# Reordering the opening stage of a fused attention and mixture-of-experts kernel on 8 cores

**Profile.** One profiled execution on the slowest core, in us unless ns is written; L12 is line 12 of the kernel. 1 busy time (PEld: TensorE's weight loads), 2 busy tenths in 40 slices (PEclk: granted clock), 3 DMA queues, 4 the chain that ended last, 5 costly groups with the idle time before them and its releaser, 6 DMA issues.

```text
span 175.3 us, 2625 instructions; the slowest of 8 cores (169.4 to 175.3 us)
## 1 busy us (share of the span) xinstructions
PE 156.3 (89%) x897; PEld 129.1 (74%) x897; DVE 111.1 (63%) x253; ACT 73.8 (42%) x169; POOL 70.4 (40%) x67
## 2 busy tenths in 40 slices
PE   7776998988999999999999999979999999989710
PEld 2663857767888998887888798758888888777510
DVE  5553737899987734445495779989622317546574
ACT  2047531255333465573433525554444493047000
POOL 7125505465229442229165244839755610000000
PEclk9996579999999999999999999999999996999965
DMA  5989999300000000000000000000000000000000
GB/s 172 159 138 345 264 194 364 153 2 0 4 0 0 0 6 0 0 0 6 0 0 0 0 4 0 0 2 0 4 0 0 0 2 4 0 0 0 0 2 30
DMA packets 3277, 8.12 MB, mean 46 GB/s; under 512 B 768, under 2 KB 1024, under 8 KB 3264
## 3 DMA queue, kind: packets, MB, share of 16 engines
q1 hardware_dynamic: 3264, 7.96, 17.3%
HBM read 7.82 MB, written 0.13 MB: 45 GB/s over the span
## 4 chain that ended last, share of the span: by engine, by line
PE 70%; DVE 12%; DMA 7%; issue 4%; ACT 3%; SPq 2%; DVEq 0%; ACTq 0%
DMA keys<-in_keys 7%; PE ps L861 5%; PE ps L727 5%; PE ps L728 5%; PE ps L852 4%; PE ps L749 4%; PE ps L759 4%; PE ps L751 4%; PE ps L750 4%; PE ps L752 4%; PE ps L772 3%; PE ps L773 3%; PE ps L775 3%; PE ps L815 3%; PE ps L788 3%
## 5 line engine op out<-in xcount | busy, mean ns | idle before, releaser
L311 POOL TENSOR_TENSOR probs_lo<-probs,probs_hi 128x512 fp32r<-128x512 f32 (+3 forms) x40 | 47.2, 1182 | 60.1 <-ACT probs_hi L422 55.8
L528 DVE TENSOR_TENSOR prob_sums<-prob_sums,probs 128x512 f32<-128x512 f32 (+3 forms) x36 | 35.2, 978 | 12.9 <-ACT probs L418 11.4
L418 ACT ACTIVATE probs<-ps 128x512 f32<-128x512 f32 (+3 forms) x40 | 21.4, 535 | 51.8 <-PE ps L759 47.9
L488 DVE TENSOR_REDUCE part_max<-ps 128x1 f32<-128x512 f32 x24 | 15.6, 686 | 17.4 <-PE ps L728 17.3
L422 ACT ACTIVATE probs_hi<-ps 128x512 fp32r<-128x512 f32 (+3 forms) x40 | 21.2, 530 | 0.0
L727 PE MATMUL ps<-xt_hi,a_hi 128*128 128x512 f32 x40 | 17.1, 428 | 3.6 <-ACT a_hi L346 2.5
L728 PE MATMUL ps<-pos_hi,q_hi_lo 128*128 128x512 f32 x40 | 16.7, 417 | 0.0
L749 PE MATMUL ps<-a_hi,xt_hi 128*128 128x512 f32 (+3 forms) x40 | 16.2, 406 | 0.0
L772 PE MATMUL ps<-probs_hi,xr_hi 128*128 128x512 f32 (+3 forms) x40 | 15.8, 395 | 0.2 <-issue 0.2
L759 PE MATMUL ps<-q_hi_max,pos_lo 68*128 68x512 f32 (+3 forms) x40 | 15.8, 394 | 0.0
L485 DVE CUSTOM_DVE_ANT_0 ps<-ps,mask 128x512 f32<-128x512 f32 x16 | 10.9, 711 | 7.5 <-PE ps L728 7.3
(11 more groups left out here) (167 smaller groups left out, 307.2 us busy)
## 6 DMA issues: line engine op xcount, KB each, us to landing
keys<-in_keys SPq DMA_DIRECT2D x4, 512.0 KB, 11.3
w_ffn<-in_ew SPq DMA_DIRECT2D x2, 768.0 KB, 15.2
x_rows<-in_x_rows SPq DMA_DIRECT2D x4, 256.0 KB, 10.8
rows<-in_rows SPq DMA_DIRECT2D x1, 579.5 KB, 13.8
query_side<-in_query_side SPq DMA_DIRECT2D x1, 512.0 KB, 3.9
w_ffn<-in_aw SPq DMA_DIRECT2D x2, 256.0 KB, 12.8
wq_rest<-in_wq_rest SPq DMA_DIRECT2D x1, 256.0 KB, 4.4
wk<-in_wk SPq DMA_DIRECT2D x1, 256.0 KB, 6.2
```

The source lines that it names most:

```text
L311: pool.tensor_tensor(dst, src, high, ALU.subtract).then_inc(S[signal], 1)
L418: act.activation(probs[:, n % PROB_BUFS, cols_of], scores[:, n % SCORE_BANKS, cols_of], ACT.Exp, scale=D ** -0.5).then_inc(S["probs_ready" ...
L528: dve.tensor_tensor(sums, sums, new, ALU.add).then_inc(S["sums_added"], 1)
```

**Starting point.**

- time, median of 2: 176.14 us
- the profiled execution: 176.96 us; span of its slowest core (5) 175.3 us
- spans of cores 0 to 7: 170.9, 172.9, 171.3, 171.2, 169.4, 175.3, 173.8, 170.8 us
- mean granted clock of cores 0 to 7: 0.977, 0.956, 0.969, 0.969, 0.977, 0.940, 0.949, 0.968
- busy on core 5: TensorE 156.3 us (89%), VectorE 111.1, ScalarE 73.8, GpSimd 70.4
- granted clock, 14.5 to 18.5 and 18.5 to 22.5 us: core 5: 0.50, 0.50; core 6: 0.70, 0.50; core 1: 0.59, 0.83; the others 1.00
- TensorE busy, core 5: 28.48 of the 30 us from 30 to 60, 39.86 of the 40 us from 60 to 100

**Reference program.**

```python
x = L0_attn_x                               # 1 x 2048 x 128, float32
# attention, 8 heads of 64, causal, position table added to q and k
q, k, v = split(x @ Wqkv.T); q = q + pe; k = k + pe
probs = softmax(where(causal, q @ k.T / 8, -inf))
x = layernorm(x + concat_heads(probs @ v) @ Wo.T)
# feed-forward: dense branch, 6 experts with top-2 choice, four rotations, a gate
xn = layernorm(x) * ln_g + ln_b
abel = gelu(xn @ aw1 + ab1) @ aw2 + ab2
nonabel = moe(xn) @ expm(g0) @ expm(g1) @ expm(g2) @ expm(g3)
gate = sigmoid([abel, nonabel] @ gc_w + gc_b)
x = layernorm(x + x + abel * (1 - gate) + nonabel * gate)
```

**Change tried.** ScalarE: the load of the constants is issued from ScalarE's queue as its first instruction (before, it was the fifth of SyncE's); the first half's query rows and a_hi banks are rounded ahead of the first keys, and the second half's query rows ahead of the first x rows and the second keys. VectorE: the mask is made ahead of the first queries. TensorE: the two banks of the second half's side stand behind unit 1 and unit 2. The keys and the rows of x lie in memory with each quarter contiguous.

```diff
+SIDE_BEHIND = {1: 0, 2: 1}
@@ sync
-                sp.dma_start(keys[:, c], ins["keys"][:, c])...
+                sp.dma_start(keys[:, c], ins["keys"][c])...
-                sp.dma_start(x_rows[:, key_tiles(c)], ins["x_rows"][:, key_tiles(c)])...
+                sp.dma_start(x_rows[:, key_tiles(c)], ins["x_rows"][c])...
             load(wk[:], "wk", "loaded_wk")
             load_chunk(0)
-            load(consts[:], "consts", "loaded_masks")
             load(gens[:], "gens", "loaded_gens")
@@ scalar
-            keys_high(0)
+            act.dma_start(consts[:], ins["consts"]).then_inc(S["loaded_masks"], 16)
             low_rows_high(0)
             scores_side_high(0)
+            keys_high(0)
+            queries_high(1)
+            low_rows_high(1)
             rows_high(0)
             keys_high(1)
-            queries_high(1)
-            low_rows_high(1)
             scores_side_high(1)
@@ vector
+            dve.wait_ge(S["keys_counted"], 1)
+            dve.wait_ge(S["loaded_masks"], 16)
+            dve.tensor_scalar(mask[:], key_index[:], last_key, NEG, ALU.is_gt, ALU.mult)...
             dve.wait_ge(S["loaded_query"], 16)
             queries(0)
             ...
             queries_low(0)
-
-            dve.wait_ge(S["keys_counted"], 1)
-            dve.wait_ge(S["loaded_masks"], 16)
-            dve.tensor_scalar(mask[:], key_index[:], last_key, NEG, ALU.is_gt, ALU.mult)...
             queries(1)
@@ tensor
-            def project_scores_side(t):
-                for h in range(H):
+            def project_scores_side(t, banks=range(2)):
+                for h in range(HB * banks[0], HB * (banks[-1] + 1)):
 ...
             for u in range(UNIT0[1]):
                 unit_scores(u)
-            project_scores_side(1)
+                if u in SIDE_BEHIND:
+                    project_scores_side(1, [SIDE_BEHIND[u]])
             turn_maxima(0)
@@ inputs
-        "keys": np.stack([x.T..., table...], axis=2), "x_rows": x.reshape(NK, P, E).transpose(1, 0, 2),
+        "keys": np.stack([x.T..., table...], axis=2).transpose(1, 0, 2, 3),
+        "x_rows": x.reshape(NQ, QT, P, E).transpose(0, 2, 1, 3),
```

More of the change, by code:

```diff
@@ L258, in load_chunk @@
             def load_chunk(c):
-                sp.dma_start(keys[:, c], ins["keys"][:, c]).then_inc(S[f"loaded_keys_{c}"], 16)
+                sp.dma_start(keys[:, c], ins["keys"][c]).then_inc(S[f"loaded_keys_{c}"], 16)
             def load_rows(c):
-                sp.dma_start(x_rows[:, key_tiles(c)], ins["x_rows"][:, key_tiles(c)]).then_inc(S[f"loaded_rows_{c}"], 16)
+                sp.dma_start(x_rows[:, key_tiles(c)], ins["x_rows"][c]).then_inc(S[f"loaded_rows_{c}"], 16)
             load(query_side[:], "query_side", "loaded_query")
@@ L563, in dense @@
                 dve.tensor_tensor(abel[:, t, :], dense_ps(t), rows[:, ROW_AB2:ROW_AB2 + P], ALU.add).then_inc(S["abel_ready"], 1)
+            dve.wait_ge(S["keys_counted"], 1)
+            dve.wait_ge(S["loaded_masks"], 16)
+            dve.tensor_scalar(mask[:], key_index[:], last_key, NEG, ALU.is_gt, ALU.mult).then_inc(S["masks_made"], 1)
             dve.wait_ge(S["loaded_query"], 16)
@@ L569, in _ @@
             queries_low(0)
-            dve.wait_ge(S["keys_counted"], 1)
-            dve.wait_ge(S["loaded_masks"], 16)
-            dve.tensor_scalar(mask[:], key_index[:], last_key, NEG, ALU.is_gt, ALU.mult).then_inc(S["masks_made"], 1)
             queries(1)
@@ L1028 @@
         "wo": a["attn_Wo"].reshape(E, H, D).transpose(2, 1, 0),
-        "keys": np.stack([x.T.reshape(P, NQ, CH), table.reshape(P, NQ, CH)], axis=2), "x_rows": x.reshape(NK, P, E).transpose(1, 0, 2),
+        "keys": np.stack([x.T.reshape(P, NQ, CH), table.reshape(P, NQ, CH)], axis=2).transpose(1, 0, 2, 3),
+        "x_rows": x.reshape(NQ, QT, P, E).transpose(0, 2, 1, 3),
         "gens": a["gens"].transpose(1, 0, 2), "gate_w": a["gate_w"],
```

**Outcome.** Run time went up by 2.0%.

| | before | after |
|---|---|---|
| time, median of all runs | 177.0 us (10 runs, 175.02 to 178.23) | 180.1 us (11 runs, 178.51 to 194.75) |
| ratio after / before | | 1.0199, 95% interval 1.0128 to 1.0271 |
| the profiled execution | 176.96 us, slowest span 175.3 us (core 5) | 181.14 us, slowest span 179.4 us (core 0) |
| spans of cores 0 to 7 | 170.9 to 175.3 us (table ahead) | 179.4, 173.2, 175.7, 173.3, 176.4, 171.9, 173.6, 175.9 us |

The kernel is about 2% slower.

What follows compares the result with a forecast made beforehand. TensorE was taken as busy nearly throughout from about 25 us, so head savings reach the end: 4.1 us plus about 1 us on core 5, 3.7 to 4.6 us off the slowest core, from 176.1 to 172.4 us (170.4 to 175.2).

Steps and rivals of the forecast that it cites:

- the sum: Whole kernel: 4.1 us earlier on core 5 plus about 1 us for the first piece; slowest core then near 170.7 us.
- the start of the units: Head, TensorE on core 5: first unit follows the 1.1 us of key rounding, at about 12.5 instead of 14.5 us.
- said to end near 17.1: Head, core 5: units end near 17.1 us, with one projection bank behind unit 1 and one behind unit 2.
- the last maximum, the small casts and the transposition follow near 18.4: Behind the units on core 5: these three are done near 18.4 us, 4.1 us earlier than before.
- I expect the full clock to stay: Head, TensorE: the gap shrinks to some 0.5 us, so the clock stays full; first piece gains about 1 us.
- The likelier bad case: Head: some core still loses its clock in a gap before the last unit, leaving 174 to 175 us; no separate chance.
- as was foreseen: Head, a core like 4: the bank between units 2 and 3 puts off the last maximum; gain only some 0.5 us.
- 6 us late: VectorE's mask: constants still landing near 11.5 us start the queries some 6 us late, kernel about 181 us; chance 4%.
- The slowest span was to be 170.7 us: Whole kernel: core 5 falls from 175.3 to about 170.2 us, leaving an undisturbed core slowest, near 170.7 us.

**Why the prediction missed.**

Forecast were 172.4 us, a gain of 2.1%; measured was a loss of 2% (ratio 1.0199, 180.1 us). The main cause is two costs that the sum did not hold, and each was shown by taking it away from the changed kernel: with VectorE's two casts (bf16 copies of two constants) made early the ratio to before is 0.9942, with the constants' load and the mask put back it is 1.0016, with both it is 0.9732 (173.48 us). The casts had come to be held by a GpSimd instruction, up to 2.12 us, and the load went with late query rows and a first stage at half rate on some cores. (Units are the matmuls that give the scores whose maxima VectorE takes; TensorE then transposes the maxima and begins the first piece. The projection is the second half's side of the scores.)

**Right: the start of the units.** The query rows and a_hi were to be rounded while the keys travel, so that the first unit starts near 12.5 us. It started at 11.6 to 12.1 us on the four cores with early loads, straight behind the projections, and at 12.11 on core 5, where it had been at 14.52. The units, said to end near 17.1, ended at 16.8 on core 5. On the other four cores the late query rows put the first unit at 14.3 to 18.6 us, against 13.0 to 14.5 on all cores before.

**Wrong, the step that failed first: "the last maximum, the small casts and the transposition follow near 18.4".** On core 5 the transposition came at 19.79. The 1.3 us allowed for all three leave the casts the 0.2 us or so that each takes alone. But ScalarE now rounds the second half's query rows ahead of the x rows; GpSimd's rest of the x rows waits for that, and its 2.34 us subtraction of the query rows stands behind in its order. The subtraction had begun 2.4 us behind the first unit (16.44 against 14.06 us, core 4 before) and now began 5.0 us behind it (17.11 against 12.11 us, core 5 after). It now covered the moment of the cast, which took 2.10 us and ended 0.08 us behind it. In the Trainium skill, SBUF — State Buffer, section "SBUF: two separate sides", the port pair that VectorE's two-port modes share with GpSimd is an exclusive lock held for a whole instruction, so that the later one blocks; the trace agrees with the blocking, since the same cast took 0.22 us where the subtraction was all but over, and 0.30 us on the one core where, with the old memory layout, it began ahead of it. That it is these ports which hold the cast, no run here shows. The hold was there before as well, on core 0 (1.09 us), core 1 (1.90 us) and core 5 (1.03 us), and could be read. On cores 0 and 1 it outlasted the projection and left TensorE gaps of 0.84 and 1.05 us; on core 5 it cost nothing, as the projection, at half clock, kept TensorE busy past it. The change took that cover away on all cores.

**Wrong: "I expect the full clock to stay".** The gap ahead of the first unit did vanish, and with it the loss of clock there. A new gap of 2.2 to 3.0 us opened ahead of the transposition, because the projection that used to fill it had moved forward: 1.04 us of the gap are left when the casts are made early, the rest is their hold. Core 1 after, busy time by stretch (PE, PEld, DVE, ACT, POOL with instructions, then granted clock, DMA share, GB/s):

```profile
15.00:18.00 3.00, 1.44 (x9) 0.88 (x8) 2.40 (x6) 2.28 (x5) 2.50 (x2) 0.95 1.05 324
18.00:20.00 2.00, 0.54 (x2) 0.54 (x3) 1.48 (x4) 0.00 (x0) 1.12 (x1) 0.50 1.06 187
20.00:22.00 2.00, 2.00 (x6) 1.26 (x6) 0.61 (x1) 0.00 (x0) 0.00 (x0) 0.50 1.03 298
```

The clock fell to 0.50 (1.2 GHz) inside the gap and stayed there through the first piece. From the transposition to the first piece's exponential it is 2.85 us at that level and 1.66 us at full clock, so some 1.2 us were lost on seven of eight cores, where before it was three. The likelier bad case that was named, a core losing its clock "in a gap before the last unit", had the right kind and the wrong place. With both costs taken away a gap of 1.04 us was left and two of eight cores still lost the clock; with the projection also back behind unit 3 there was no gap, none did, and the ratio was 0.9639 (0.9523 to 0.9755). So no gain of the split is seen, though the two times do not settle a loss either (0.9732, 0.9638 to 0.9825, with the split): it also put 0.6 us of VectorE idle time ahead of the last maximum, as was foreseen.

**Wrong: the load of the constants.** It was judged by when it lands alone: harmless on a queue of its own, or 6 us late. It landed early enough: the mask began at 4.7 to 8.1 us, ahead of the first projected bank on every core. What was not asked is what it does to the load beside it. Started together with the 512 KB of query rows, these 8.5 KB went with a late landing of them: 5.7 to 6.9 us after the issue on cores 0, 2, 4 and 7, where before it was 3.8 to 5.1 on all eight. One core of each pair (0 and 1, 2 and 3, and so on) was hit. With the load and the mask back in their old places all cores started their projection by 6.0 us; with only this load left on ScalarE's queue in the kernel without the held casts, four cores started at 7.4 to 7.9 us and the ratio went from 0.9732 to 0.9896.

Over all kernels profiled, once each: with the load on ScalarE's queue exactly one core of each of sixteen pairs started at 6.4 us or later (up to 7.9), with it in its old place one core in three of sixteen pairs (6.4 to 7.0 us). So lateness is not this load's alone, but the load made it the rule and made it longer. Such a core's TensorE idles for up to 2.7 us ahead of its first projection, and the worst of them then run their matmuls at half rate for 10 to 13 us; two of these six cores have a recorded clock of 0.50 for it, the other four 1.00. What keeps the rate down so long is open. That the metric is the slowest of eight cores makes it count in full. In the Trainium skill, DMA: Bandwidth & Descriptors, section "Issuing engines are not separate DMA queues", loads issued from different engines run on the same 16 DMA engines and interleave, and a second issuer saves only sequencer time; the landing times agree, since the constants landed 0.2 to 0.4 us behind the query rows on every core.

**Near, and in part by luck: the sum for what it held.** The slowest span was to be 170.7 us; with the two costs away it is 170.6 us in the profiled run, which is the fastest of four (172.33 us; the median is 173.48). The transposition on core 5 comes at 18.74 us there, where 18.4 had been forecast. But the way from spans to the time was loose: 4.6 us off 176.1 are 171.5 us, and the 172.4 took 3.7 us off without a reason; and the 176.1 us, of two runs, lay below the 177.0 of ten. The layout of the keys moved nothing: with the old one put back the ratio is 1.0214 (1.0080 to 1.0349).

**What to carry to other kernels.**

When work that filled a wait is moved forward or one engine's order changes, follow it through every engine that takes its output: a wait that was covered becomes the path. Here it was a VectorE copy that fell inside a GpSimd instruction, and a copy that can be made once, early, should not stand on the path. A small load issued beside the first large one was not free here (0.9896 against 0.9732): with the slowest of eight cores as the metric, one late core is enough, so compare the starts of all cores before and after such a move.

**What was not expected of the hardware.**

In the eight profiled runs 19 cores started their first projection at 6.4 us or later. Thirteen of them ran all of it at half rate, two a part, and four none. Six went on so for 10 us or more, all of them with the constants' load on ScalarE's queue and starts at 7.4 to 7.9 us; in each of the four profiled runs with the load there the slowest core was one of the six. On core 0 after, behind 2.04 us of idle time, the sixteen L699 matmuls took 3.78 us and the L709 ones 3.78, where the cores with early query rows needed 2.1 to 2.5 and 2.05; the full rate came back only at the second half's projection at 20.58 us, 13 us later, though TensorE was busy almost without a break. The record gives 1.00 as the granted clock for all of it:

```profile
5.00:12.00 7.00, 4.96 (x20) 4.03 (x19) 1.62 (x3) 0.00 (x0) 0.26 (x1) 1.00 0.98 274
12.00:20.00 8.00, 8.00 (x35) 7.51 (x34) 3.57 (x6) 3.58 (x6) 2.49 (x2) 1.00 1.02 309
```

Core 4 of the same run, behind 2.41 us, had its full rate back at 10.99 us, after 3.6 us; its record gives 0.52 from 8 to 11 us. Core 3 with the old memory layout, behind 2.17 us of idle time, ran just such a long stretch as core 0, sixteen L709 matmuls in 3.78 us among them, and there the record gives the lower clock:

```profile
9.00:19.00 10.00, 10.00 (x43) 9.36 (x44) 4.65 (x6) 3.29 (x5) 2.50 (x2) 0.50 1.02 279
```

So core 0 was probably at 1.2 GHz as well, under a record of 1.00, and durations, not the recorded clock alone, have to be read there. The Trainium skill, TensorE: Matmul & The Clock Gate, section "Seeing it yourself", warns that such clock records can be unreliable; a record of 1.00 beside matmuls at half rate agrees. Why it stayed low through such unbroken work is open. This long stretch is what made late query rows so dear: on core 0 the query rows landed 2.5 us later than on core 5 (6.9 against 4.4 us), and the first unit came 6.5 us later (18.59 against 12.11 us).
